# A four-layer graph network: weight set-up and edge-mask set-up joined into one program

### Which function is being tuned?

```python
def reference(x, src, dst, edge_attr_128, L0_gnn_W, ...):
    edge_index = jnp.stack([src, dst])
    h = jnp.maximum(_layernorm(x, axis=-1), 0.0)
    x = x + _L0_gnn_ref(h, edge_index, L0_gnn_W, L0_gnn_att_src, L0_gnn_att_dst, L0_gnn_bias)   # GAT, 4 heads
    h = jnp.maximum(_layernorm(x, axis=-1), 0.0)
    x = x + _L1_gnn_ref(h, edge_index, edge_attr_128, L1_gnn_u, batch0, L1_gnn_W1, L1_gnn_b1, L1_gnn_W2, L1_gnn_b2)
    h = jnp.maximum(_layernorm(x, axis=-1), 0.0)
    x = x + _L2_gnn_ref(h, edge_index, L2_gnn_W, L2_gnn_b)
    h = jnp.maximum(_layernorm(x, axis=-1), 0.0)
    x = x + _L3_gnn_ref(h, edge_index, L3_gnn_W1, ..., L3_gnn_W2, ...)                         # two GAT convolutions
    return x

# what the GAT layers do with attention vectors and edges
a_src = jnp.einsum('nhd,hd->nh', xp, att_src)          # xp = x @ W, so W and att_src can be folded once
alpha = jax.nn.leaky_relu(a_src[src] + a_dst[dst], 0.2)
amax = jax.ops.segment_max(alpha, dst, num_segments=N)
e = jnp.exp(alpha - amax[dst])
denom = jax.ops.segment_sum(e, dst, num_segments=N)
out = jax.ops.segment_sum(xp[src] * (e / denom[dst]), dst, num_segments=N)
```

### Which lines change?

The two set-ups no longer open a block each. Their per-engine programs are kept in a dictionary, the mask programs as generators with one `yield`, and `set_up` runs them in a single block. On each engine the order is: the mask program up to its `yield`, the whole weight program, the rest of the mask program. SyncE so issues the four edge-list loads, then the weight loads, then the store of `pos`. VectorE builds the masks up to the reciprocal of the counts, then folds weights and splits biases, then makes the selection matrices. TensorE does the mask transposes, then that of `w2`, then the spread transposes of the selection loop. The work and its instructions stay the same, but for one wait of TensorE on the identity matrix. The temporary buffers of both set-ups now exist side by side, and the one-column result `CC` moves into the PSUM bank of `w2t`, so that PSUM holds all of them. The edge buffers are allocated ahead of the weights.

```diff
+def keep(programs, engine):
+
+    def kept(program):
+        programs[engine] = program
+    return kept
...
-def load_weights(nc, ctx, a):
+def load_weights(nc, ctx, tmp, a):
...
-        w2t = tmp.enter_context(nc.psum_tensor("w2t", [P, D], F32))
+    w2t = tmp.enter_context(nc.psum_tensor("w2t", [P, D + 1], F32))
...
-        block = tmp.enter_context(nc.Block())
+    programs = {}
...
-        @block.sync
+    @keep(programs, "sync")
...
-        @block.vector
+    @keep(programs, "vector")
...
+    w.spare = w2t
+    w.ident_step, w.programs = ident_step, programs
     return w
...
-def load_edges(nc, ctx, w, a):
+def edge_buffers(nc, ctx, a):
...
+    return e
+
+
+def load_edges(nc, ph, e, w, a):
...
-    CC = ph.ps("cc", [R, 1], 1)[0]
+    CC = w.spare[0:R, D:D + 1]
...
+    @keep(programs, "sync")
+    def _(sp):
+        sp.dma_start(SRC[:, :], a["src"].rearrange("(p t) -> p t", t=T)).then_inc(loaded, 16)
+        sp.dma_start(DX[:, 1:T + 1], dst).then_inc(loaded, 16)
+        sp.wait_ge(edges_set, 1)
+        sp.dma_start(DX[1:R, 0:1], dst[0:R - 1, T - 1:T]).then_inc(loaded, 16)
+        sp.dma_start(DX[0:R - 1, T + 1:T + 2], dst[1:R, 0:1]).then_inc(loaded, 16)
+        yield
+        sp.wait_ge(node_ready, 1)
+        sp.dma_start(e.pos.rearrange("(p j) a -> p (j a)", p=EP), e.node[:, :]).then_inc(e.pos_set, 16)
+
+    @keep(programs, "gpsimd")
+    def _(pool):
...
+        pool.iota(e.place[:, :], [[1, R]], base=N, channel_multiplier=R)
+        yield
+        pool.wait_ge(eq_ready, 2)
...
+    @keep(programs, "tensor")
+    def _(pe):
+        pe.wait_ge(w.ident_step, 2)
+        pe.wait_ge(mats_ready, 2)
...
+        pe.wait_ge(rc_ready, 1)
+        pe.transpose(RDOWN[:, :], RC[:, :], w.ident[0:R, 0:R]).then_inc(rdown_done, 1)
+        yield
+        pe.wait_ge(owner_ready, 1)
+        for u in range(e.units):
...
+    @keep(programs, "vector")
+    def _(dve):
...
+        dve.reciprocal(RC[:, 1:Q], CNT[:, :]).then_inc(rc_ready, 1)
+        yield
+        for u in range(e.units):
+            dve.wait_ge(spread_done, u + 1)
+            dve.tensor_tensor(e.sel[:, TG * u:TG * u + TG, :], at(SPREAD, u)[:, :, 0:Q],
+                              OWNER[:, TG * u:TG * u + TG, None].to_broadcast([Q, TG, Q]), ALU.is_equal)\
+                .then_inc(sel_ready, 1)
+        dve.wait_ge(rdown_done, 1)
+        dve.tensor_copy(e.rcount[:, :], RDOWN[:, :])
+    e.programs = programs
+
+
+def set_up(nc, weights, edges):
+
+    def between(engine, eng):
+        parts = edges[engine](eng)
+        next(parts)
+        weights[engine](eng)
+        next(parts, None)
+
     with nc.Block() as block, nc.allow_non_contiguous_dma("one index per partition"):
         @block.sync
         def _(sp):
+            between("sync", sp)
...
-        w = load_weights(nc, ctx, a)
-        e = load_edges(nc, ctx, w, a)
+        ph = Phase(nc, "mask")
+        e = edge_buffers(nc, ctx, a)
+        w = load_weights(nc, ctx, ph.ctx, a)
+        load_edges(nc, ph, e, w, a)
+        set_up(nc, w.programs, e.programs)
+        ph.end()
         sparse_and_dense(nc, ctx, w, e, a, (t2, t3, t4), out)
```

More of the change, by code:

```diff
@@ new lines, in load_weights @@
+    w2raw, b0, b1b, b4 = (tmp.enter_context(nc.sbuf_tensor(n, [P, D], F32)) for n in ("w2raw", "b0", "b1b", "b4"))
+    att = [tmp.enter_context(nc.sbuf_tensor(f"att{k}", [P, n], F32))
+           for k, n in enumerate((D, D, C3 * P, C3 * P, D, D))]
+    prod = tmp.enter_context(nc.sbuf_tensor("prod", [P, 8, C3 * P], F32))
+    w2t = tmp.enter_context(nc.psum_tensor("w2t", [P, D + 1], F32))
+    lpart = [tmp.enter_context(nc.sbuf_tensor(f"lpart{k}", [3, 1, D + 2], BF16)) for k in range(3)]
+    lpartf = [tmp.enter_context(nc.sbuf_tensor(f"lpartf{k}", [3, 1, D + 2], F32)) for k in range(3)]
@@ new lines, in load_weights @@
+    lrest = tmp.enter_context(nc.sbuf_tensor("lrest", [3, 1, D + 2], F32))
+    lsum = tmp.enter_context(nc.sbuf_tensor("lsum", [3, 1, D + 2], F32))
+    part = [tmp.enter_context(nc.sbuf_tensor(f"part{k}", [3, 3, D], BF16)) for k in range(3)]
+    partf = [tmp.enter_context(nc.sbuf_tensor(f"partf{k}", [3, 3, D], F32)) for k in range(3)]
+    rest = tmp.enter_context(nc.sbuf_tensor("rest", [3, 3, D], F32))
+    parts_sum = tmp.enter_context(nc.sbuf_tensor("parts_sum", [3, 3, D], F32))
+    part_step = tmp.enter_context(nc.semaphore("part_step"))
@@ new lines, in load_weights, with rows @@
+    loaded = tmp.enter_context(nc.semaphore("weights_loaded"))
+    ident_step = tmp.enter_context(nc.semaphore("ident_step"))
+    prod_ready = tmp.enter_context(nc.semaphore("prod_ready"))
+    w2_turned = tmp.enter_context(nc.semaphore("w2_turned"))
+    programs = {}
+    def rows(ap):
+        return ap.rearrange("(a n) -> a n", a=1).to_broadcast([P, ap.shape[0]])
+    loads = [
+        (w.w0[:, 0:D], a["L0_gnn_W"]), (w.w1x[:, :], a["L1_gnn_W1"][0:D, :]),
+        (w.w1e[:, :], a["L1_gnn_W1"][D:2 * D, :]), (w.w1b[:, :], a["L1_gnn_W2"]),
+        (w2raw[:, :], a["L2_gnn_W"]), (w.w3[:, 0:C3 * P], a["L3_gnn_W1"]),
+        (w.w4[:, :, 0:D], a["L3_gnn_W2"].rearrange("(c p) n -> p c n", p=P)),
+        (b0[:, :], rows(a["L0_gnn_bias"])), (w.b1[:, :], a["L1_gnn_b1"].rearrange("(p a) -> p a", a=1)),
+        (b1b[:, :], rows(a["L1_gnn_b2"])), (w.b2[:, :], rows(a["L2_gnn_b"])),
+        (b4[:, :], rows(a["L3_gnn_bias2"])),
+    ] + [(w.b3[:, c:c + 1], a["L3_gnn_bias1"][c * P:(c + 1) * P].rearrange("(p a) -> p a", a=1))
+         for c in range(C3)] + [
+        (t[:, :], rows(a[n].rearrange("h d -> (h d)"))) for t, n in zip(att, (
+            "L0_gnn_att_src", "L0_gnn_att_dst", "L3_gnn_att_src1", "L3_gnn_att_dst1",
+            "L3_gnn_att_src2", "L3_gnn_att_dst2"))]
@@ new lines, in _ @@
+    @keep(programs, "sync")
+    def _(sp):
+        for dst, src in loads:
+            sp.dma_start(dst, src).then_inc(loaded, 16)
+    @keep(programs, "gpsimd")
+    def _(pool):
+        pool.memset(w.half[:, :], -0.5)
+        pool.memset(w.ones[:, :], 1.0)
+        pool.memset(w.ident[:, :], 0.0).then_inc(ident_step, 1)
+        pool.wait_ge(ident_step, 1)
+        pool.affine_select(out=w.ident[:, :], in_=w.ident[:, :], compare_op=ALU.not_equal, fill=1.0,
+                           base=0, pattern=[[-1, P]], channel_multiplier=1).then_inc(ident_step, 1)
@@ new lines, in _, with link @@
+    @keep(programs, "tensor")
+    def _(pe):
+        pe.wait_ge(ident_step, 2)
+        pe.wait_ge(loaded, 16 * len(loads))
+        pe.transpose(w2t[:, 0:D], w2raw[:, :], w.ident[:, :]).then_inc(w2_turned, 1)
+    @keep(programs, "vector")
+    def _(dve):
+        dve.wait_ge(loaded, 16 * len(loads))
+        folds = [(w.w0[:, 0:D], att[0][:, :], H0, w.w0[:, D:D + H0]),
+                 (w.w0[:, 0:D], att[1][:, :], H0, w.w0[:, D + H0:D + 2 * H0]),
+                 (w.w3[:, 0:C3 * P], att[2][:, :], H3, w.w3[:, C3 * P:C3 * P + H3]),
+                 (w.w3[:, 0:C3 * P], att[3][:, :], H3, w.w3[:, C3 * P + H3:C3 * P + 2 * H3])]
+        for c in range(C3):
+            folds.append((w.w4[:, c, 0:D], att[4][:, :], 1, w.w4[:, c, D:D + 1]))
+            folds.append((w.w4[:, c, 0:D], att[5][:, :], 1, w.w4[:, c, D + 1:D + 2]))
+        for n, (weight, row, heads, out) in enumerate(folds):
+            width = weight.shape[1]
+            dve.tensor_tensor(prod[:, n, 0:width], weight, row, ALU.mult).then_inc(prod_ready, 1)
+        for n, (weight, row, heads, out) in enumerate(folds):
+            width = weight.shape[1]
+            dve.wait_ge(prod_ready, n + 1)
+            last = dve.tensor_reduce(out, prod[:, n, 0:width].rearrange("p (h d) -> p h d", h=heads), AX, ALU.add)
+        last.then_inc(prod_ready, 1)
+        dve.wait_ge(prod_ready, len(folds) + 1)
+        dve.wait_ge(w2_turned, 1)
+        dve.tensor_copy(w.w2[:, :], w2t[:, 0:D])
+        dve.tensor_scalar(w.w2h[:, :], w2t[:, 0:D], 0.5, None, ALU.mult)
+        chain = Chain(dve, part_step)
+        def link(ins):
+            chain.upto(chain.add(ins))
+        link(dve.memset(lrest[:, 0, D:D + 2], 0.0))
+        link(dve.tensor_copy(lrest[:, 0, 0:D], b4[0:3, :]))
+        for k in range(3):
+            link(dve.tensor_copy(lpart[k][:, :, :], lrest[:, :, :]))
+            link(dve.tensor_copy(lpartf[k][:, :, :], lpart[k][:, :, :]))
+            if k < 2:
+                link(dve.tensor_tensor(lrest[:, :, :], lrest[:, :, :], lpartf[k][:, :, :], ALU.subtract))
+        link(dve.tensor_scalar(lsum[:, :, :], lpartf[0][:, :, :], w.ident[0:3, 0:1], None, ALU.mult))
+        for k in (1, 2):
+            link(dve.scalar_tensor_tensor(out=lsum[:, :, :], in0=lpartf[k][:, :, :], scalar=w.ident[0:3, k:k + 1],
+                                          in1=lsum[:, :, :], op0=ALU.mult, op1=ALU.add))
+        dve.tensor_copy(w.b4_parts[:, :], lsum[:, 0, :])
+        dve.wait_ge(ident_step, 2)
+        for k, bias in enumerate((b0, b1b, w.b2)):
+            link(dve.tensor_copy(rest[:, k, :], bias[0:3, :]))
+        for k in range(3):
```

(192 more changed lines are left out.)

19 lines of the change are left out of this document (removed).

### What did one profiled run look like?

How to read it: one execution, slowest core, us unless ns; L and a number is a source line. 1 busy time by engine, 2 the same in 40 slices (tenths; PEclk the granted TensorE clock), 3 DMA queues, 4 the chain that set the end, 5 groups by cost and what they waited for, 6 DMA issues and landing times. The chain is left out here.

```text
span 2673.6 us, 42425 instructions
## 1 busy us (share of the span) xinstructions
PE 2146.0 (80%) x12041; PEld 1501.2 (56%) x12041; DVE 1907.8 (71%) x5068; ACT 1564.1 (59%) x3752; POOL 1714.2 (64%) x1387
## 2 busy tenths in 40 slices
PE   3599999997799899968889799986799999400575
PEld 2466666665566566645666477764466666200453
DVE  5699999989888787947999776669766665300532
ACT  0588888876668687746767677764455554100121
POOL 0888888858888888437776788823332220377387
PEclk9799999997899999988989999998799999755555
DMA  1344455443555454445666466642334443211142
GB/s 26 91 149 151 154 152 162 152 105 63 115 129 157 126 149 138 148 122 151 211 211 206 157 189 181 180 144 82 109 121 129 140 131 123 69 42 40 51 120 80
DMA packets 232923, 344.37 MB, mean 129 GB/s; under 512 B 68279, under 2 KB 86224, under 8 KB 232691
## 3 DMA queue, kind: packets, MB, share of 16 engines
q1 hardware_dynamic: 178291, 303.36, 36.8%
q0 software_dynamic: 54400, 38.30, 7.1%
HBM read 161.91 MB, written 179.95 MB: 128 GB/s over the span
## 5 line engine op out<-in xcount | busy, mean ns | idle before, releaser
L721 POOL TENSOR_TENSOR db_rs<-db_ve,half 128x4 f32<-128x4 f32 x98 | 150.2, 1533 | 370.2 <-DVE db_ve L793 369.2
L78 ACT ACTIVATE da_h<-da_x,da_nm,da_rs 128x128 f32<-128x128 f32 x784 | 322.3, 490 | 71.5 <-DVE da_nm L72 71.1
L482 POOL TENSOR_TENSOR da_rs<-da_ve,half 128x4 f32<-128x4 f32 x294 | 313.6, 1078 | 66.1 <-DVE da_ve L615 63.2
L99 PE MATMUL db_pa<-w,db_c1t 128*128 128x130 f32 x1568 | 242.2, 300 | 0.0
L412 DVE BATCH_NORM_STATS2 da_st<-da_x 128x6 f32<-128x256 f32 x588 | 222.8, 420 | 7.8 <-DMA da_x<-in_x_dram 5.5
L563 PE MATMUL da_p<-ident,da_h 128*128 128x128 f32 x1176 | 172.6, 286 | 67.1 <-DVE da_x L650 40.8
L773 PE MATMUL db_pa<-db_ht,w 128*128 128x512 f32 x392 | 203.8, 645 | 18.3 <-ACT db_ht L741 18.3
L99 PEld LDWEIGHTS db_pa<-w,db_c1t 128*128 128x128 f32 x1568 | 203.1, 201 | 25.6 <-issue 3.8
L2308 POOL DMA_INDIRECT src<-t,e_at x100 | 121.2, 1212 | 135.6 <-POOLq L401 99.6
L516 ACT ACTIVATE da_ht<-da_p 128x512 f32<-128x512 f32 x294 | 168.6, 595 | 42.7 <-PE da_p L563 40.6
L563 PEld LDWEIGHTS da_p<-ident,da_h 128*128 128x128 f32 x1176 | 142.0, 148 | 86.8 <-DVE da_h L66 39.5
(11 more groups left out here) (334 smaller groups left out, 5978.8 us busy)
## 6 DMA issues: line engine op xcount, KB each, us to landing
t<-db_g SPq DMA_DIRECT2D x97, 260.0 KB
da_x<-in_x_dram SPq DMA_DIRECT2D x98, 256.0 KB, 3.2
db_x<-t SPq DMA_DIRECT2D x98, 256.0 KB
t<-da_h SPq DMA_DIRECT2D x97, 256.0 KB, 3.5
t<-da_x SPq DMA_DIRECT2D x97, 256.0 KB
out_dram<-db_out SPq DMA_DIRECT2D x97, 256.0 KB
l_x<-dst_rows SPq DMA_DIRECT2D x50, 224.0 KB
third<-p_vs SPq DMA_DIRECT2D x25, 448.0 KB
```

The costliest lines, as they stand in the source:

```text
L78: last = act.activation(out[:, j, :], x[:, j, :], ACT.Relu, bias=nm[:, j:j + 1], scale=rs[:, j:j + 1])
L99: last = pe.matmul(pa[:, j, 0:D + 2], ct[:, c, j, :], w.w4[:, c, :], start=False, stop=j % 2 == 1 and c == w.C3 - 1)
L482: pool.tensor_tensor(at(RS, u)[:, :], at(VE, u)[:, :], w.half[:, 0:TG], ALU.pow).then_inc(rstd_ready[k], 1)
L721: pool.tensor_tensor(at(RS, u)[:, :], at(VE, u)[:, :], w.half[:, 0:TG], ALU.pow).then_inc(rstd_ready, 1)
```

### How fast was the old version?

| | before |
|---|---|
| median of 3 runs | 2669.36 us (2667.30 to 2671.09) |
| the profiled execution's own time | 2675.3 us |
| its span | 2673.6 us |
| TensorE matmul busy (PE) | 2146.0 us, 80% |
| VectorE busy (DVE) | 1907.8 us, 71% |
| GpSimd busy (POOL) | 1714.2 us, 64% |
| ScalarE busy (ACT) | 1564.1 us, 59% |

### Faster or slower?

Faster: a run takes 0.52% less time than it did.

The change takes the kernel from 2669.36 to 2655.60 us (medians of 5 runs each: 2667.30 to 2671.09 and 2651.95 to 2662.56). The ratio is 0.9948, 95% interval 0.9933 to 0.9962: 13.8 us or 0.5% faster.

The account below looks back on a forecast made before the run. VectorE was taken as the set-up's chain: minus 14.25 us of masks, plus 1.49 weight delay, minus 1.36 spread wait, sum minus 14.1; 2669.4 less 14 gives 2655.4 us, range 2649 to 2662.

Parts of the forecast that it names:

- Does the mask work fit in the wait?: Set-up, VectorE: masks run from near 4.7 to near 14.8 us, wholly in the idle time before weights land at about 18.1.
- The stretch that goes away: Set-up, VectorE: 30.97 to 45.22 us leaves the chain, minus 14.25 us; the first spread wait goes too, minus 1.36.
- The term that was wrong: Set-up loads: four mask issues ahead put the weight loads back by 1.49 us, so weights land at about 18.1 us.
- The term that was said and not added: Selection loop and first microseconds: TensorE restarting slowly and more loads sharing queues may together give one microsecond back.
- Does the gain reach the end?: Selection loop, barrier and everything behind: they keep their lengths and only start earlier.
- The other side: Dense stage, TensorE: one more granted-clock dip of 66.8 us costs 20 us, time about 2675 us; slower given 0.02.

### Why was the prediction right?

The prediction said 2655.4 us within 2649 to 2662, and the kernel took 2655.6, against 2669.4 before. The direction, the mechanism and the size held. One term of the sum was wrong, another was said and not added, and that the forecast lies within 0.2 us of the measured time is luck.

**Main cause.** VectorE, the engine that the set-up waits for, sat idle for 16.60 us until the last weight had landed, and the 10.1 us of mask work now lie in that wait, because the edge loads are issued ahead of the weight loads and the mask code stands ahead of the fold code. The first load of the dense stage went from 66.09 to 50.98 us. With the masks put back behind the folds, in the joined block and with all loads where the change has them, it was 61.66: 10.68 of the 15.11 us come from hiding the masks. The other 4.43 are the wait for edge data (3.59 us before the first mask cast, none in that kernel), the gap between the blocks and a few tenths by which the selection loop scatters. Both orders are needed: with VectorE's order of the change but the edge loads behind the weights, the dense stage started at 61.59. With two blocks again and only the buffers moved, it started at 65.47, and the time was that of before (ratio 0.9997, interval 0.9985 to 1.0010).

**Does the mask work fit in the wait?** The forecast had the masks run from 4.7 to 14.8 us. They ran from 3.71 to 13.83. Edge data landed 2.9 us after the first issue, not 3.86; the length, 10.12 us, was right. The mask work fitted, and as it was done before the weights came, its earlier end gained nothing.

**The stretch that goes away.** The forecast took 14.25 us of masks and their data plus the 1.36 us wait for the first transposes of the selection loop off the chain, 15.61 us together. Measured, that loop starts at 30.94 instead of 46.58, 15.64 us sooner, although the weights came 0.06 us later: 15.70 us went away.

**The term that was wrong.** The forecast added 1.49 us because four edge loads go out first and push the weight loads back. The last weight load was indeed issued 1.54 us later (9.82 to 11.36), but the weights were complete at 16.66 instead of 16.60: 0.06 us, not 1.49. So the start of the selection loop moved by 15.64 us and not by the 14.12 of the forecast's sum; 0.5 us of that is lost in the loop (see the next term), and the set-up shrank by 15.1 us. The step that failed is "issued later, so landed later by as much". It held for the fourteen loads ahead of the attention rows, the last of which landed at 9.74 us before and at 11.16 after. The six attention rows made it up: before, they needed up to 6.8 us from issue to landing, after the change 5.3. This is no scatter: three traces without loads ahead of the weights have 6.7 or 6.8, four with edge loads there 5.3 or 5.4. Where the rows stand in the list is not why they are slow: issued ahead of all other weight loads they still took up to 6.0 us, and the matrices behind them 4.6 to 5.8 instead of 1.8 to 2.3. Yet four further loads ahead of the list moved the issue by 1.68 and the landing by 1.60. Why the first 1.5 us were swallowed and the next 1.7 were not stays open.

**The term that was said and not added.** The forecast allowed one microsecond back for a slow restart of TensorE and for busier queues, and then took 14 us off all the same. The slow restart is there. VectorE finds two units of the loop ready and then waits 0.60 us for the third. From its start to the small copy behind it the loop took 18.54, 18.18 and 18.09 us in the three kernels in which TensorE goes into it straight from the mask transposes (before, two blocks, masks behind the folds), and 18.52 to 19.06 us in the five traces in which it stops there while VectorE folds the weights. The means are 18.27 and 18.84: about 0.6 us, with a scatter nearly as large. Of the 100 transposes of the loop, 16 to 23 are slow (0.42 us each; the others 0.27) in those three traces and 24 to 33 in the five. In the first trace of the change the loop took 0.5 us more than before, and so 15.11 of the 15.64 us reach the dense stage.

**Does the gain reach the end?** The forecast said that everything behind the set-up only starts earlier. The times agree: a start 15.11 us sooner gave 13.8 us (10.1 to 17.9 by the interval), a start 4.43 us sooner gave a ratio of 0.9984 (0.8 to 7.8 us), and with the edge loads last 4.50 us sooner gave 0.9975 (3.5 to 9.9 us). The change measured again gave 0.9942 (0.9924 to 0.9960), which is 15.5 us of 2672.4 (10.7 to 20.3). The two profiled spans differ by 23.4 us, which looks like a second gain of 8 us in the dense stages. Both intervals exclude it. The stretch from the last load of the first dense stage to the first gather took 1215.8 to 1226.5 us over eight profiled executions of seven kernels, and the first pair of profiles happened to hold both ends; a gain of a few us there is neither shown nor excluded. Single executions of one kernel scatter by some 10 us, so that 2655.6 lies within 0.2 us of the forecast is chance.

**The other side.** The forecast's way to a slower kernel was one more dip of TensorE's granted clock, at plus 20 us. It did not happen. The mean granted clock was 0.886 before and 0.884 to 0.889 in the runs of the change. The dip at the start of the dense stage moved along with that stage: the granted clock is 0.50, the 1.2 GHz level, from 68.0 to 105.3 us before and from 51.2 to 92.0 us after.

**Early loads, late waits.** The Trainium skill, "DMA: Bandwidth & Descriptors", section "Rules for kernel authors", advises to issue a DMA early, compute, and wait on its semaphore late. The trace agrees: the wait of 16.60 us became one of 2.83 with the same loads. The kernels with one half undone add that the early issue must be that of the data which the first compute needs, and that the compute must stand ahead of the wait in its engine's own program: either half alone left the start of the dense stage at about 61.6 us.
